# A graph network's front: neighbour sums first, node records later, flag in a register

## The chip, the cores and the metric

One core of one Trainium2 chip. The metric is the device time of one execution in microseconds; of several runs the median counts.

## The reference, cut to what matters

```python
x = _layernorm(x + L0(x, adj, rel_pair_index, Wq, bq, Wk, bk))   # x: 1354 x 512, adj: 0/1, about 5 neighbours a row
x = _layernorm(x + L1(x, adj, W, a1, a2, W1, b1, W2, b2, W3, b3, W4, b4))

# L0: scores are 0 but on the listed edges that adj has; the diagonal is 1e-7
att = ((q[sub] * k[obj]).sum(-1) / sqrt(64)); scores[:, sub, obj] = att
scores = where(adj, scores, -inf); attn = softmax(scores); return attn.sum(heads) / 8 @ x
# L1: graph attention over the neighbours, then four dense layers
Wh = x @ W; e = leaky_relu(Wh@a1 + (Wh@a2).T); att = softmax(where(adj, e, -9e15)); h = elu(att @ Wh)
return relu(relu(relu(h @ W1.T + b1) @ W2.T + b2) @ W3.T + b3) @ W4.T + b4
```

Of 10,000 listed pairs only a few are neighbours. So a row of L0 is the mean of its neighbours, but for at most 128 rows with such an edge ("slots"), which are worked out apart.

## The kernel before, in words

N = 1354 rows stand in NT = 11 tiles of 128 partitions. The program is `front`, then `layer1_sparse`, each a block in which the five engines run their own instruction lists, tied by semaphores; a block ends with a barrier. Then every engine loads a flag (L185, `load_flag`) and branches over a dense version, which these inputs don't need.

`front` does this for each tile t. Vector turns the adjacency rows (`adjt`, two buffers) into bf16 codes without the diagonal (`mask_code`, L841) and lists the up to 16 neighbours (`neighbours`, L848 to L861: keys, four MAX8, merges, a count). PE transposes the codes (`flip`, L594), Scalar copies them from PSUM to `near0` (`turn`, L450). PE sums over the neighbours (`mix`, L633): `x` is split into three bf16 parts (`xpart`, made by Scalar's and Vector's casts, L521, L524, L1045, L1048), and each of three passes of 11 products adds one part in bank `Y`. Scalar keeps the sum in `ybuf` (`keep_y`, L491) and stores it. Vector adds the own row and takes the statistics (`residual`, L867), Scalar and Vector make the norm (`deviation`, `finish_norm`, `apply`, L467), SyncE stores the row (`store_x1`, L343). PE transposes it (`turn_x`, L649), Scalar copies (`keep_flip`, L472), PE multiplies by `wcat` (`wh`, L655: 8 float32 products of 264 columns, two instructions each), Scalar copies that (`record`, L497) and SyncE stores it as the node's record in `node_records` (`store_record`), from which layer 1 gathers. Scalar also makes the tile's slot masks (`slots_of`, L477, L1092 to L1096), after PE's `first_slots` (L599).

The order is written out by hand, in a loop over s = 1 to 10 on each engine. In step s, PE does the sum of tile s and at its end the record of tile s - 1. In steps 3 to 6 it also transposes the query and key weights (`turn_weights`, L623).

The edge chain: Vector computes an index for each listed pair (L818 to L828), GpSimd fetches adj there, with 79 indirect DMAs of 128 elements (L404, `got`). Then: `meet`, `columns` and `places` (a rank for each hit), one-hot matrices (`one_hots`, L911, three buffers) and `pick` (L682), which puts the hits in slots; `slot_ends`, gathers of the rows of both ends (L413), `spread_keys`, `unique_slots`, `same_rows` (duplicates), `turn_rows` and `queries` (L709), `attend`, `spread_scores`, `top_scores`, the exponential (L572), `shares`, `own_rows`, `slot_rows` (L994 to L1001, with a root on Scalar between), transposes and a last `project`, and two indirect DMAs (L428, L434) that overwrite the slots' rows in `x1_rows` and `node_records`. Before the change, the steps 8 to 10 hold the first half of this chain. `make_tables` (L733) and `fill_tables` turn the neighbour lists into the lists of gathers of layer 1.

Layer 1 gathers records by GpSimd (L1587), weighs and sums them (L1730, L1880) and runs the dense layers (L1845, L1915).

## Time and profile before

| | us |
|---|---|
| median of 3 runs | 398.49 (395.99 to 399.55) |
| profiled execution | 392.72 |
| its span, first to last instruction | 391.1 |
| busy: PE, Vector, Scalar, GpSimd | 313.6, 271.2, 165.9, 201.4 |
| mean granted clock of TensorE | 0.924 |
| front, until layer 1's first instruction | 224.8 |

All times in the text are us from the span's start. The profiled execution's own time is 1.6 us over its span. In the rows PE is TensorE's matmul, PEld its weight load, DVE VectorE, ACT ScalarE, POOL GpSimd, SPq SyncE's queue. A row of a timeline may hold several instructions of one line (xcount), and its us run from the start of the first to the end of the last.

### The profile page before, as it was taken

The numbers are of one execution on the slowest core, as the hardware profiler recorded it, in microseconds if no ns is written. First come the engines' busy times: TensorE is split into PE (matmuls) and PEld (weight loads), VectorE is DVE, ScalarE is ACT, GpSimd is POOL, SyncE is SP. The second block draws the span as 40 slices with busy tenths as digits, with TensorE's granted clock in tenths as the row PEclk, the third lists the DMA queues.
The fourth block names the chain that finished last, engine by engine and source line by source line (L and its number), as shares of the span: only waits on it lengthen the run. The fifth ranks groups of instructions, "written<-read, shape, count | busy, mean of one in ns | idle before, by whom it ended". The sixth has DMA issues, their size and how long they took to land. (4 is left out here: it accounts for less than half of the span.)

```text
span 391.1 us, 5419 instructions
## 1 busy us (share of the span) xinstructions
PE 313.6 (80%) x1858; PEld 194.7 (50%) x1858; DVE 271.2 (69%) x660; ACT 165.9 (42%) x362; POOL 201.4 (52%) x169
## 2 busy tenths in 40 slices
PE   0469999999999999798754578298999899999940
PEld 0146456656655666553534353145645565564620
DVE  7895887458546867885874365777676989885680
ACT  2674775567475635260353051042434415144310
POOL 3687788788778700300101178888887886100110
PEclk9999999999999999999985657588999999999995
DMA  8975252333143211230240066665766656300330
GB/s 275 238 246 153 89 183 77 111 127 125 57 153 127 84 67 57 79 128 4 83 148 5 10 147 172 185 175 185 192 196 163 177 166 164 108 27 16 120 151 22
DMA packets 27070, 48.82 MB, mean 125 GB/s; under 512 B 10400, under 2 KB 11445, under 8 KB 27035
## 3 DMA queue, kind: packets, MB, share of 16 engines
q1 hardware_dynamic: 17150, 26.59, 20.8%
q0 software_dynamic: 8192, 18.96, 18.1%
q10 hardware_dynamic: 1692, 2.85, 1.9%
q8 instruction: 16, 0.26, 0.3%
q14 instruction: 20, 0.16, 0.1%
HBM read 37.08 MB, written 11.71 MB: 125 GB/s over the span
## 5 line engine op out<-in xcount | busy, mean ns | idle before, releaser
L404 POOL DMA_INDIRECT got<-in_adj,eidx x79 | 97.7, 1237 | 31.1 <-issue 23.8
L1587 POOL DMA_INDIRECT g_G<-node_records,nbr x64 | 87.8, 1373 | 21.5 <-issue 18.8
L1880 PE MATMUL Zg<-g_G,g_slots 128*128 128x512 f32 x128 | 60.4, 624 | 6.2 <-DVE g_G L1730 6.2
L655 PE MATMUL WP<-wcat,xT 128*128 128x264 f32 x176 | 42.0, 392 | 6.0 <-ACT xT L472 6.0
L1880 PEld LDWEIGHTS Zg<-g_G,g_slots 128*128 128x128 f32 x128 | 25.5, 202 | 34.4 <-issue 31.0
L655 PEld LDWEIGHTS WP<-wcat,xT 128*128 128x128 f32 x176 | 32.6, 190 | 12.9 <-ACT xT L472 7.9
L633 PE MATMUL FY<-mlpn,near 128*128 128x512 bf16 x121 | 31.7, 400 | 5.9 <-ACT mlpn L521 4.3
L1730 DVE TENSOR_TENSOR g_G<-g_G,g_wgt 128x3072 f32<-128x3072 f32 (+2 forms) x12 | 36.0, 2996 | 0.6 <-ACT g_wgt L1635 0.6
L867 DVE SCALAR_TENSOR_TENSOR nodes<-nodes,scale,ybuf 128x512 f32<-128x512 f32 x11 | 8.3, 753 | 34.4 <-ACT ybuf L491 34.4
L1621 ACT ACTIVATE g_o<-MPg,bias 128x256 f32<-128x256 f32 (+1 forms) x30 | 13.4, 455 | 42.3 <-PE MPg L1845 42.3
L633 PE MATMUL FY<-xmid,near 128*128 128x512 bf16 x121 | 28.3, 382 | 0.0
L633 PE MATMUL FY<-xlo,near 128*128 128x512 bf16 x121 | 27.9, 379 | 0.0
L1596 POOL TENSOR_TENSOR stat<-stat,g_half 128x1 f32<-128x1 f32 (+1 forms) x4 | 3.3, 826 | 41.9 <-DVE stat L1754 41.9
L1845 PE MATMUL MPg<-g_encT,w1T 128*128 128x256 f32 (+1 forms) x96 | 22.2, 388 | 0.9 <-ACT g_encT L1626 0.7
L633 PEld LDWEIGHTS FY<-mlpn,near 128*128 128x128 bf16 x121 | 12.0, 105 | 20.7 <-ACT mlpn L521 8.4
L1915 PE MATMUL OPg<-w4T,g_o 128*128 128x512 f32 x44 | 20.0, 595 | 0.5 <-ACT g_o L1621 0.5
L491 ACT COPY ybuf<-FY 128x512 f32<-128x512 f32 x11 | 6.4, 583 | 32.0 <-PE FY L633 32.0
L1845 PEld LDWEIGHTS MPg<-g_encT,w1T 128*128 128x128 f32 x96 | 17.8, 202 | 3.8 <-ACT g_encT L1626 0.9
L594 PE MATMUL MT<-identb,codes 128*128 128x128 bf16 x121 | 9.7, 236 | 12.5 <-DVE codes L841 12.5
L467 ACT ACTIVATE nodes<-nodes,stat 128x512 f32<-128x512 f32 x11 | 8.9, 812 | 25.1 <-DVE stat L883 25.1
L852 DVE MAX8 cand<-keys 128x8 f32<-128x339 f32 (+3 forms) x44 | 19.3, 500 | 0.4
L633 PEld LDWEIGHTS FY<-xlo,near 128*128 128x128 bf16 x121 | 11.8, 99 | 13.9 <-issue 0.6
(324 smaller groups left out, 585.1 us busy)
## 6 DMA issues: line engine op xcount, KB each, us to landing
adjt<-in_adj SPq DMA_DIRECT2D x10, 677.0 KB, 4.4
node_records<-recb SPq DMA_DIRECT2D x10, 264.0 KB, 2.2
adj_x_rows<-ybuf ACTq DMA_DIRECT2D x10, 256.0 KB, 2.0
x_rows<-nodes SPq DMA_DIRECT2D x10, 256.0 KB
g_x<-x_rows SPq DMA_DIRECT2D x10, 256.0 KB, 3.0
nodes<-in_x SPq DMA_DIRECT2D x2, 1024.0 KB, 8.1
out<-g_x SPq DMA_DIRECT2D x1, 2048.0 KB
got<-in_adj,eidx POOLq DMA_INDIRECT x79
```

Of the source, the lines that this page charges most:

```text
L404: nc.gpsimd.indirect_dma_start(out=got[:, e:e + 1], out_offset=None, in_=adj.rearrange("a (b k) -> (a b) k", k=1), in_offset=bass.Indirect ...
L467: nc.scalar.activation(nodes[:, t, :], nodes[:, t, :], ACT.Identity, scale=stat[:, 3, t:t + 1], bias=stat[:, 2, t:t + 1]).then_inc(normed, 1)
L594: last = nc.tensor.transpose(MT[:, j * P:(j + 1) * P], codet[t % 2][:, j * P:(j + 1) * P], identb[:, :])
L633: last = nc.tensor.matmul(Y[:, :], near0[t % 2][:, j, :], xpart[n][:, j, :], start=(j == 0 and n == 0), stop=(j == NT - 1 and n == 2))
L655: last = nc.tensor.matmul(WP[:, half, 0:HR], rows[:, f, :], wcat[:, f, half * HR:(half + 1) * HR], start=(f == 0), stop=(f == FT - 1))
L852: top8 = nc.vector.max(cand[0:rows, 8 * k:8 * k + 8], keys[0:rows, c0:c1])
L1587: nc.gpsimd.indirect_dma_start(out=G[t % 3][:, c, :], out_offset=None, in_=v["rec_dram"], in_offset=bass.IndirectOffsetOnAxis(ap=nbr[:, t, ...
L1621: nc.scalar.activation(dst, MP[:, m[0] % 2, 0:w], ACT.Relu, bias=bias[:, b:b + 1]).then_inc(mm_used, 1)
L1730: TT(g, g, wgt[t % 2][:, c0:c1, :].rearrange("p c (h d) -> p c h d", d=1) .to_broadcast([P, c1 - c0, HEADS, DK]), ALU.mult).then_inc(prod_ ...
L1845: last = nc.tensor.matmul(MP[:, m[0] % 2, 0:w], l, r, start=(n == 0), stop=(n == len(terms) - 1))
L1880: last = nc.tensor.matmul(Z[:, t % 2, :], slots[t % 2][:, c, :], G[t % 3][:, c, 0:D], start=(c == 0), stop=(c == chunks(t) - 1))
L1915: last = nc.tensor.matmul(OP[:, t % 2, :], o3[:, f, j * P:(j + 1) * P], w4T[:, f, :], start=(f == 0), stop=(f == 1))
```

## The change

The first loop does all the neighbour sums. Only in four of its steps (`LATE`) does it also make a record, of tiles 0 to 3; those of 4 to 10 come after the last sum and alternate on PE with the edge chain, which has left the loop. Tiles 0 and 1 (`FIRST`) are summed in float32 from `nodes`, with masks in `near32`, over the room of the query weights, whose load now waits for these two sums. From tile 4 on even records use the bank of the flips (`MT`), odd ones `WP`, and odd ones from 3 on a second buffer `xTb`. The bias loads go from SyncE's queue to Scalar's, GpSimd's three iotas ahead of the gathers, the edge indices behind Vector's first code. `top_scores` adds the penalty straight to the scores. Scalar loads its function tables with small activations of their own. The dense weights' loads wait for the last sum and alternate with the last records' stores. Each engine loads the flag into a register within layer 1's block, once it is made, and layer 1's block ends without GpSimd's drain. The diff, cut to its core:

```diff
-        (flag,) = load_flag(nc, flags[0:1, 1:2])
-        with nc.If(flag == 0):
+        with nc.If_cmp(fits, 0, "IS_EQ"):
...
+        FIRST = 2
+        LATE = {2: 0, 5: 1, 8: 2, 10: 3}
...
+        MF = MT[:, :].bitcast(F32)
+        banks = lambda t: ([MF[:, 0:512], MF[:, 512:1024]] if t > 3 and t % 2 == 0 and t < NT
+                           else [WP[:, 0, :], WP[:, 1, :]])
+        rowsT = lambda t: xTb if t >= 3 and t % 2 else xT[:, :, :]
...
         @block.sync
             load_adj(0)
+            load_x(0)
+            load_x(1)
+            load_adj(1)
+            load_x(2)
...
+            load_adj(3)
+            sp.wait_ge(y_full, FIRST)
             for k, name in enumerate(("Wq", "Wk")):
...
-            for s in range(1, NT + 1):
-                store_x1(s - 1)
-                if s >= 2:
-                    store_record(s - 2)
+            store_x1(0)
+            for s in range(FIRST, NT):
                 if s + 2 < NT:
                     load_adj(s + 2)
-            load_dense_weights(v, sp, w_in)
-            store_record(NT - 1)
+                store_x1(s - 1)
+                if s - 1 in LATE:
+                    store_record(LATE[s - 1])
...
         @block.scalar
+            turn(0)
+            degrees(0)
+            for t in range(8):
+                cast_high(t)
+            score_weights()
+            cast_middle(0)
+            turn(1)
+            cast_middle(1)
+            keep_y(0)
...
+            for s in range(FIRST, NT):
+                if 3 <= s - 1 <= 6:
+                    keep_weights(s - 4)
+                slots_of(s - 2)
+                if s - 1 in LATE:
+                    record(LATE[s - 1])
                 deviation(s - 1)
+                if s in LATE:
+                    keep_flip(LATE[s])
+                    apply(s - 1)
+                    keep_y(s)
+                if s + 1 < NT:
+                    turn(s + 1)
+                    degrees(s + 1)
+                if s not in LATE:
                     apply(s - 1)
+                    keep_y(s)
+            keep_flip(4)
+            slots_of(NT - 2)
+            record(3)
+            keep_flip(5)
             deviation(NT - 1)
+            record(4)
             apply(NT - 1)
+            load_table(ACT.Exp)
+            slots_of(NT - 1)
+            keep_flip(6)
+            record(5)
...
         @block.tensor
+            def mix_whole(t):
+                pe.wait_ge(near0_ready, t + 1)
+                for j in range(NT):
+                    if t == 0 and j % 4 == 0:
+                        pe.wait_ge(x_in[j // 4], 32 if j // 4 == len(TG) - 1 else 16)
+                    last = nc.tensor.matmul(Y[:, :], near32[t][:, j, :], nodes[:, j, :], start=(j == 0),
+                                            stop=(j == NT - 1))
...
+                    if t == 0 and j == 8:
+                        flip(1)
+                    if t == 1 and j in (2, 4, 6, 8):
...
+                        turn_w(j // 2 - 1)
+                last.then_inc(y_full, 1)
...
+            mix_whole(0)
+            pe.wait_ge(y_kept, 1)
+            mix_whole(1)
+            flip(2)
+            pe.wait_ge(blk_ready, 5)
+            first_slots(0)
             weight_sums()
-            mix(0, 2)
-            for s in range(1, NT):
+            for s in range(FIRST, NT):
                 pe.wait_ge(y_kept, s)
+                mix(s, 0)
                 first_slots(s - 1)
-                mix(s, 0)
+                if s in LATE:
+                    turn_x(LATE[s])
+                mix(s, 1)
+                if s + 1 < NT and s not in LATE:
+                    flip(s + 1)
+                mix(s, 2)
                 if 3 <= s <= 6:
                     turn_weights(s - 3)
...
+                if s + 1 < NT and s in LATE:
                     flip(s + 1)
+                if s == NT - 1:
+                    turn_x(4)
+                if s in LATE:
+                    wh(LATE[s])
+            first_slots(NT - 1)
+            columns()
+            turn_x(5)
+            places()
+            wh(4)
+            pick(0, 3)
+            turn_x(6)
+            wh(5)
+            pick(3, 6)
+            turn_x(7)
+            wh(6)
+            pick(6, len(EC))
+            turn_x(8)
+            wh(7)
+            spread_keys()
+            turn_rows()
+            spread_unique()
+            queries()
+            turn_x(9)
+            wh(8)
+            spread_scores()
+            turn_x(10)
+            wh(9)
+            make_tables()
             own_rows()
-            make_tables()
+            wh(10)
...
         @block.vector
             mask_code(0)
+            edge_indices()
             dve.wait_ge(revn_ready, 1)
             neighbours(0)
+            mask_code(1)
+            for t in range(NT):
+                cast_rest(t)
+                if t >= 1:
+                    cast_low(t - 1)
+                if t == 3:
+                    residual(0)
+                if t == 4:
+                    finish_norm(0)
+                    mask_code(2)
+            cast_low(NT - 1)
+            neighbours(1)
+            for s in range(FIRST, NT):
                 residual(s - 1)
                 if s + 1 < NT:
                     mask_code(s + 1)
+                finish_norm(s - 1)
                 neighbours(s)
+            meet()
+            column_sums()
+            residual(NT - 1)
+            place_edges()
+            one_hots(0, 3)
+            finish_norm(NT - 1)
+            one_hots(3, len(EC))
+            list_rows()
+            slot_ends()
+            unique_slots()
+            same_rows()
+            row_degrees()
             attend()
...
     (top_scores)
                     link(TT(t8[:, half, :], bank[:, :].rearrange("p (h s) -> p h s", s=P),
-                            same[:, :].rearrange("p (h s) -> p h s", h=1).to_broadcast([P, HEADS // 2, P]), ALU.mult))
-                link(TT(t8[:, :, :], t8[:, :, :], wide(penal[:, :]), ALU.add))
+                            penal[:, :].rearrange("p (h s) -> p h s", h=1).to_broadcast([P, HEADS // 2, P]), ALU.add))
...
     (layer1_sparse)
-        block = ctx.enter_context(nc.Block())
+        block = ctx.enter_context(nc.Block(no_gpsimd_drain=True))
...
-            TT(flags[0:1, 1:2], cnt3[:, 0:1], cnt3[:, 2:3], ALU.mult)
+            TT(fit, cnt3[:, 0:1], cnt3[:, 2:3], ALU.mult).then_inc(flag_ready, 1)
+            dve.wait_ge(flag_ready, 1)
+            dve.reg_load(fits[mybir.EngineType.DVE], fit)
```

## Rows read from the trace of the kernel before

**Rows 1.** windows by stage: us, busy us (count) by engine, granted clock, DMA share, GB/s

```profile
66.00:79.50 13.50, 12.89 (x75) 8.40 (x74) 8.19 (x24) 8.33 (x21) 10.76 (x10) 1.00 0.34 111
...
184.00:200.00 16.00, 10.93 (x46) 7.66 (x46) 12.40 (x30) 8.23 (x17) 0.99 (x1) 1.00 0.43 133
...
200.00:212.00 12.00, 5.16 (x134) 4.05 (x134) 5.96 (x17) 3.83 (x9) 0.00 (x0) 0.58 0.05 16
...
235.00:262.00 27.00, 17.70 (x137) 9.37 (x137) 18.16 (x41) 4.61 (x9) 22.24 (x16) 0.73 0.66 183
```

**Rows 2.** timeline of one step: start, us, engine, line, operation, count

```profile
74.24 0.58 ACT L491 COPY ybuf<-FY 128x512 f32<-128x512 f32 x1 [2.39 <-PE FY L633]
...
74.86 0.76 DVE L867 SCALAR_TENSOR_TENSOR nodes<-nodes,scale,ybuf 128x512 f32<-128x512 f32 x1 [4.89 <-ACT ybuf L491]
...
75.71 1.34 ACT L450 COPY near<-MT 128x1408 bf16<-128x1408 bf16 x1
...
75.86 3.83 PE L655 MATMUL WP<-wcat,xT 128*128 128x264 f32 x16 [0.61 <-ACT xT L472]
...
80.71 0.18 ACT L477 COPY ell<-FMI 128x1 f32<-128x1 f32 x1
...
83.35 0.84 ACT L1096 ACTIVATE slotT<-dist 128x768 bf16<-128x768 f32 x1
...
83.52 0.08 DVE L861 DVE_READ_ACCUMULATOR there<-ell,ones 128x1 f32 x1
...
87.86 0.58 ACT L491 COPY ybuf<-FY 128x512 f32<-128x512 f32 x1 [2.37 <-PE FY L633]
```

**Rows 3.** timeline, the start and the first product of tile 3

```profile
10.13 0.20 DVE L828 CAST eidx<-ef 128x79 int32<-128x79 f32 x1
...
39.47 0.58 ACT L491 COPY ybuf<-FY 128x512 f32<-128x512 f32 x1 [2.23 <-PE FY L633]
...
66.05 2.54 PE L633 MATMUL FY<-mlpn,near 128*128 128x512 bf16 x11
```

**Rows 4.** timeline of the tail

```profile
177.20 3.60 PE L709 MATMUL FPB<-turned,natural 128*128 128x512 f32 x8
...
180.90 0.69 DVE L951 TENSOR_TENSOR natural<-FPA,rest 128x512 f32<-128x512 f32 x1 [4.34 <-PE FPB L709]
...
183.21 0.58 ACT L491 COPY ybuf<-FY 128x512 f32<-128x512 f32 x1 [9.26 <-PE FY L633]
...
184.07 1.22 DVE L956 TENSOR_TENSOR d<-ident,c 128x1024 f32<-128x1024 f32 x1
...
191.04 1.22 DVE L967 TENSOR_TENSOR d<-d,penal 128x1024 f32<-128x1024 f32 x1
...
194.46 1.28 ACT L572 ACT_TABLE_LOAD   x1
...
203.19 0.69 DVE L994 TENSOR_TENSOR natural<-FPA,natural 128x512 f32<-128x512 f32 x1
...
211.55 0.55 DVE L1001 TENSOR_SCALAR natural<-natural,c 128x512 f32<-128x512 f32 x1
...
213.94 6.29 PE L655 MATMUL WP<-wcat,natural 128*128 128x264 f32 x16 [0.68 <-ACT natural L583]
...
220.81 0.19 ACT L499 COPY esd<-WP 128x16 f32<-128x16 f32 x1
...
224.82 0.24 POOL L1581 IOTA g_rows<- 128x128 f32 x1 [2.01 <-POOLq L210]
```

**Rows 5.** the lines of the gathers (L404) and adjacency loads (L338)

```profile
L404 POOL DMA_INDIRECT got<-in_adj,eidx x79: 992/997/2364, 11.3 to 130.7; - x79
...
DMA to landing us min/median/max: 4.0/4.4/13.6
```

**Rows 6.** waits of SyncE over the span, and DMA queues of 386.3 to 392

```profile
SPq L1527 <- DMA out<-g_x: 4.7, 1, 4.7
...
q14 instruction: 6, 0.05, 3.2%
```

More of the change, by code:

```diff
@@ new lines, in score_weights @@
+            def score_weights():
+                act.wait_ge(bias_full, 1)
+                act.wait_ge(blk_set, 1)
+                for k in range(2):
+                    for r in range(2):
+                        at, src = r + HEADS * k, 45 + FT * k
+                        nc.scalar.copy(ablkf[r * DK:(r + 1) * DK, at:at + 18 * (FT - 1) + 1:18],
+                                       MI[r * DK:(r + 1) * DK, src:src + FT]).then_inc(blk_ready, 1)
+                nc.scalar.copy(bias[:, 0:13], MI[:, 32:45]).then_inc(blk_ready, 1)
@@ L540, in _ @@
+            deviation(0)
+            keep_turned_w(0)
+            cast_middle(4)
+            apply(0)
+            keep_turned_w(1)
+            cast_middle(5)
+            cast_middle(6)
+            keep_turned_w(2)
+            cast_middle(7)
+            keep_turned_w(3)
+            cast_middle(8)
+            keep_y(1)
+            turn(2)
+            cast_middle(9)
+            cast_middle(10)
+            degrees(2)
             act.wait_ge(sums_full, 1)
@@ L650, in turn_x, with project @@
                 last.then_inc(tx_full, 1)
-            def project(rows):
+            def project(rows, t):
                 for half in range(2):
                     for f in range(FT):
-                        last = nc.tensor.matmul(WP[:, half, 0:HR], rows[:, f, :], wcat[:, f, half * HR:(half + 1) * HR],
+                        last = nc.tensor.matmul(banks(t)[half][:, 0:HR], rows[:, f, :], wcat[:, f, half * HR:(half + 1) * HR],
                                                 start=(f == 0), stop=(f == FT - 1))
```

311 lines of the change are left out of this document (132 added, 179 removed).

## The prediction, made before the change was run

> **What bounds the kernel now.** I read the windows by stage first [rows 1]. The span falls into two programs run one after the other: the front (first layer, until 224.8 us) and the sparse second layer (224.8 to 391.1). The change reorders the front only, apart from the flag. From 66 to 79.5 us TensorE is busy for 12.89 of 13.5, so here PE is the bound; from 184 to 200 it is 10.93 of 16, and from 200 to 212 it is 5.16 of 12 at a mean of 0.58 of the clock. Then the timeline of one step [rows 2]: the step from one kept neighbour sum (`ybuf`, 74.24) to the next (87.86) takes 13.62 us, and the node's record (`WP<-wcat,xT`, 3.83 us) stands between the two sums. Scalar's slot mask takes 80.71 to 84.19, 3.48 us; Vector's step is 74.86 to 83.60, 8.74 us, after which it idles some 5. So the step is PE's, and PE's step is three bf16 sums (7.1 us, a third being a row of 2.54 [rows 3] that overlaps its neighbour), one record with transposes (3.8 + 0.6, + 0.8 waiting for its copy), the flip of the mask (0.8) and small things. Last the timeline of the tail [rows 4]: the last sum is kept at 183.21 to 183.79 and the front still needs 41 us: two records, scores, softmax, tables, the changed rows, and the scatter.
>
> **The change, part by part.** All times are against the profiled execution: span 391.1 us, 392.72 us with what lies around it. The runs shown have a median of 398.49, 5.8 us above it; I add the difference found here to that median.
>
> *1. The start.* Tiles 0 and 1 are summed in float32 straight from `nodes`: 11 products of two instructions each at 3.60 / 8 = 0.45 us for the queries [rows 4], that is 9.5 to 9.9 us where three bf16 passes take 7.1. This is +2.5 us of PE for each of the two, but the first sum no longer waits for the casts, which it did until 39.47 [rows 3]. Vector codes tile 0 before the edge indices (ends about 8), PE flips, Scalar copies (1.34 [rows 2]) until 11, and the sum with the flip of tile 1 and the bias transpose runs until 22.2; kept at 22.8. The second, with four weight transposes of 0.6, runs until 35. What is late next is Vector. Its queue until the second candidate list is 6.3 (fills) + 1.6 (code) + 4.1 (indices, the last at 10.13 to 10.33 [rows 3]) + 4.3 (neighbours 0) + 1.6 + 22 casts of 0.69 + residual 1.9 + norm 1.2 + code 1.6 + neighbours 4.3 = 42.1, and with the stalls against Scalar's middle casts some 45. PE takes the first third of sum 2 at 39.6 and then waits, in `first_slots(1)`, for that list until 45. Sum 2 and record 0 end at 55.1, where the sum of tile 3 begins. Before, its first product stood at 66.05 [rows 3] with records 0 and 1 done. So 10.9 us gained, one record (some 4.4) postponed.
>
> *2. The short steps.* From there a step without a record is: sums 7.1, first slots 0.3, flip 0.8 = 8.2, then `keep_y`. Scalar in that step: flip landed at 6.1, copy 1.34, degrees 0.5, `apply` 0.8, `keep_y` 0.6, so 9.4. Vector's 8.7 fits under it. A step with a record (`LATE`) takes 12.6, and step 5 takes 13.9 because the two weight transposes (1.3) stand ahead of the flip. Steps 3, 4, 6, 7, 9 at 9.4 are 47.0; step 5 13.9; step 8 12.6; step 10 until its sum 8.2: 81.7. The last sum is full at 136.8, where before it was kept from 183.21 [rows 4]: 46 us earlier, with eight records still to do instead of two, and with the whole edge chain (placed inside steps 9 and 10 before) still to come.
>
> *3. The edge gathers.* Their indices are ready 2 us later (12.1 against 10.33), so the 79 gathers of `got`, which ran 11.3 to 131.7 [rows 5], end at about 134 and land by 136.5. That hides just under the last step (Vector's neighbours end near 136). If that cover is gone, every us counts, as `meet` is queued ahead of everything. The three iotas now go ahead of the gathers, into 7.3 us in which GpSimd idled: nothing.
>
> *4. The tail, walked.* PE: transposes 4 and record 3 to 141.2, columns, the wait for record 3 to be copied (Scalar has 3.48 us of slots first), places: 143.9; record 4 147.6; picks 0 to 2 149.6; record 5 153.9; picks 155.8; record 6 with its wait for a buffer 160.7; picks 163.3; record 7 167.6; keys 168.3; the two gathered rows land about 169.4; queries (2 x 3.6) 171.9 to 178.9; Vector's `attend` (180.90 to 185.29 before, 4.4 [rows 4]) 183.4; scores 185.4. In `top_scores` the two multiplies by `same` become adds of the penalty and the add of 1.22 us goes [rows 4]: 4.9 instead of 6.0, to 190.3. The exponentials have lost their table load of 1.28 (191.6), `shares` 3.7: 195.3. PE has meanwhile records 8 and 9 behind the queries and the tables, which now stand ahead of `own_rows` and wait for Scalar's Sqrt load: 196.7, `own_rows` 197.9. Vector's rows with the root 3.7 (8.9 before, 203.19 to 212.10, as Scalar had tables and a load of 1.28 ahead): 201.6. Transposes, copy, projection 3.8 (it was 6.29 at the low clock [rows 4]), copy 0.9: 208.1. Scatter to the next block as before, 221.0 to 224.8 [rows 4], 3.8: 211.9. Some sixty handshakes stand in this walk and I have rounded most of them away; I add 1.5: 213.4. The front is then 11.4 us shorter. Bounds: 15 if nothing is lost at the hand-overs; 4 if the waits come out as the former tail's did, whose PE was idle a third of the time.
>
> *5. The end.* The last store is issued at 381.12 and waited for 4.7 us [rows 6]; from 386.3 to 391.1, 4.8 us hold the block's barrier, the load of the flag on every engine and the branch. The loads go under other work. Before's rows don't show them singly: bounds 0 and 4.8, and also up to 1 us lost, since Vector now waits for its own flag amid the first gathers (it has 27 - 18.16 us idle there [rows 1]). I take 1.5, near the low end, since six fetches of instructions still lie in that stretch [rows 6] and the branch stays. The Trainium skill, "Runtime: NRT & Kernel Launch", section on instruction fetch mechanics, says that a taken branch to a target outside the window already fetched stops the engine for a fetch by DMA. By that rule nearly nothing of the 4.8 would go, by the bare reading of the loads most of it.
>
> *6. The second layer itself.* It starts on the same work. From 235 to 262 its rate is that of GpSimd's gathers (22.24 of 27 us busy) and PE runs at 0.73 of the clock there without being the bound. I take 0, with 2 either way.
>
> Sum: -11.4 - 1.5 = -12.9, rounded to -13: 379.7 against 392.72, and 385.5 against the median of 398.49.
>
> **The rivals.**
> *A, the adjacency rows become the bound.* Two buffers hold them, and a load waits for the keys of the tile two before. The loop is keys, issue and landing (0.45 + 4.4 [rows 5]), code 1.6, norm 1.2, keys 1.6: 9.3 to 9.5, no shorter than my short step. For it: no slack at all, and the first loads share the queues with 2 MB of query weights. Against it: record steps have 3 us of slack, and landing is 4.0 at best. If landings take 1.3 longer in the five short steps, 6.5 us go: -6.5, 392.0.
> *B, slower: the tail falls to the low clock.* Place: the eight records, queries and tables after the last sum. Price: 6.29 - 3.83 = 2.5 us for each record, 7 for the queries [rows 4]. It decides from five records at the low clock, or two and the queries, which eat the 13; with the queries and six records in it, 22 us: +9, 407.5. For it: in the former tail the clock fell at 202, after a stretch in which PE was busy 10.93 of 16 us in short pieces [rows 1], and here PE waits for picks, rows and copies. Against it: by my walk PE is busy over 90% from 137 to 200. The Trainium skill, "TensorE: Matmul & The Clock Gate", section on oscillation in real kernels, holds that matmul bursts with long waits between them fall back to the low clock time after time. By that rule the late part, from 196 on, would lose 2.5 in the projection too: 388.
> *C, the postponed work cancels the gain.* The last sum comes 46 us earlier but records and edge chain stand in one line, and each turns on Scalar's slot masks and copies. If each of the eight records costs 1.4 us more at its two copies than I walked, 11 us go: 396.5, no change that can be measured.
>
> **How the numbers follow.** Forecast as walked, 0.63; A 0.14; C 0.12; B 0.08; the rest, 0.03, is better than all this. The range runs from 379 (no loss at hand-overs and 4 us at the end) to 395.5, which takes in A and half of C. A measurement of this kernel can tell about 1% (4 us) from no change. Faster by over 1%: forecast, A, the rest and nothing of C and B: 0.80. Within 1%: C and a bit: 0.12. Slower: 0.08.
>
> **What would show it.** Right: `ybuf` kept first at about 23, the last at 137 to 140; short steps of 9.4 to 9.7 us; the second block's first instruction at 212 to 215; the exponential without a load ahead; projection near 3.8. Wrong: steps with Vector waiting for `adjt` (A); the granted clock under 1 between 140 and 200 (B); PE idle for over 12 us in that window waiting for Scalar's copies (C); Vector reaching the first steps much later than 45, which would shift everything one for one; the edge gathers landing after 138.

## The result and the profile after

The changed kernel takes 382.61 us (median of 4 runs, 378.79 to 385.65) where the kernel before takes 397.46 in the same runs (395.99 to 399.55): a ratio of 0.9584, 95% interval 0.953 to 0.9638. The ratio leaves out runs that lie over 1.5% above the fastest of their kernel, here 385.23 and 385.65, so it is lower than the quotient of the medians, 0.963. Forecast were 385.5, with 379 to 395.5 as the range. The profiled execution took 378.79 us with a span of 376.8, against 392.72 and 391.1.

Three points of time divide the gain. The second block's first instruction came at 224.82 [rows 4] and comes at 212.82: 12.0 us. From there to the issue of the last store it took 156.3 us and takes 155.05: 1.25. From that issue to the end it took 10.0 and takes 8.9: 1.05. The sum is the 14.3 us of the span.

The windows by stage of the changed kernel (busy us and count of PE, weight loads, DVE, ACT, POOL; granted clock, DMA share, GB/s):

```profile
64.10:72.80 8.70, 8.65 (x55) 4.88 (x55) 7.82 (x23) 7.31 (x17) 7.08 (x6) 1.00 0.49 166
...
103.10:111.70 8.60, 7.88 (x42) 4.12 (x44) 7.56 (x22) 5.43 (x12) 6.77 (x7) 1.00 0.51 143
...
137.90:160.00 22.10, 19.63 (x136) 17.38 (x135) 11.51 (x34) 13.64 (x32) 0.00 (x0) 1.00 0.26 81
160.00:180.00 20.00, 17.52 (x89) 12.12 (x88) 9.38 (x29) 3.76 (x10) 3.98 (x4) 0.91 0.42 135
180.00:212.80 32.80, 23.02 (x208) 17.58 (x206) 22.00 (x51) 8.29 (x24) 2.55 (x2) 0.90 0.07 26
```

The first two windows are short steps, with PE busy 8.65 of 8.70 us (two weight transposes are in it) and 7.88 of 8.60; a step took 13.62 [rows 2]. The last three are what follows the last sum. It is 75 us long, since eight records and the whole edge chain now stand there, but PE works in 60 of them, at 0.90 of the clock or more. Before, PE worked 5.16 of 12 us at 0.58 in that part [rows 1].

The timeline of the start, for PE and then for Vector:

```profile
24.54 2.84 PE L705 MATMUL FY<-nodes,natural 128*128 128x512 f32 x6 [0.68 <-ACT ybuf L509]
...
36.98 5.08 PE L674 MATMUL FPA<-ablk,turned 128*128 128x16 f32 x32 [0.19 <-ACT turned L532]
42.29 4.14 PE L695 MATMUL FY<-mlpn,near 128*128 128x512 bf16 x10 [0.22 <-issue]
46.28 0.38 PE L660 MATMUL FMI<-count,before 128*128 128x1 f32 x2
...
56.19 1.03 PE L695 MATMUL FY<-mlpn,near 128*128 128x512 bf16 x4
```

```profile
46.15 0.08 DVE L951 DVE_READ_ACCUMULATOR there<-ell,ones 128x1 f32 x1
```

Tile 3's sum begins at 56.19, where it began at 66.05 [rows 3]. No wait of PE shows before the first slots (L660, 46.28). But they begin 0.05 us after Vector's list is done (46.23), and the work ahead of them runs at the lower level of the clock: the score weights' sums take 5.08 us, the first third of tile 2's sum 4.14 us where the same row usually takes 2.32. In three of the kernels below (experiments 1, 2 and 8) the clock stayed high there. This is the same place in `both_in_two`, with its windows:

```profile
40.31 2.32 PE L696 MATMUL FY<-mlpn,near 128*128 128x512 bf16 x10
45.80 0.58 PE L661 MATMUL FMI<-count,before 128*128 128x1 f32 x2 [3.17 <-DVE there L952]
```

```profile
40.30:42.50 2.20, 2.19 (x10) 0.87 (x9) 2.20 (x3) 2.13 (x10) 1.77 (x2) 1.00 0.02 1
...
46.00:50.50 4.50, 4.50 (x14) 2.28 (x15) 4.25 (x12) 0.98 (x3) 3.58 (x4) 0.50 1.00 344
```

There PE stands for 3.17 us until Vector's list comes, and the low clock follows behind the wait. In all thirteen executions of the changed kernel and its variants the first slots start 0.13 or 0.14 us after Vector's last instruction for the list starts, wherever that lies between 45.66 and 50.63. So Vector's list is what sets this point.

The timeline of Vector around the step of tile 9, and the line of SyncE for the same rows:

```profile
116.78 0.65 DVE L928 MEMSET codes<- 64x704 uint32 x1 [0.20 <-issue]
122.81 1.56 DVE L931 SCALAR_TENSOR_TENSOR codes<-adjt,offd 74x1354 bf16<-74x1354 f32 x1 [5.38 <-DMA adjt<-in_adj]
```

```profile
112.00 0.27 SPq L343 DMA_DIRECT2D adjt<-in_adj  x1
```

Tile 10 has 74 rows. Its 391 KB were issued at 112.00 and Vector could begin at 122.81, 10.8 us later. In the midst of this the DMA engines are almost idle, and they were in the kernel before, where the same transfer was issued at 134.82 and nothing waited for it. The windows of both (the changed kernel first):

```profile
118.00:122.00 4.00, 2.79 (x15) 1.20 (x13) 0.00 (x0) 0.51 (x4) 3.02 (x4) 1.00 0.15 54
...
138.00:141.00 3.00, 3.00 (x20) 1.78 (x18) 0.44 (x2) 0.43 (x2) 0.00 (x0) 1.00 0.13 52
```

The transfer runs at some 50 GB/s with a DMA share of 0.13 to 0.15, so traffic of others does not hold it up. The neighbour sums were kept at 103.12, 111.71, 129.29 and 137.88, so the step that waited took 17.6 us, the one behind it 8.6.

The tail, for PE, ACT and DVE, each in order of time:

```profile
171.52 4.04 PE L788 MATMUL FPA<-turned,natural 128*128 128x512 f32 x8 [0.25 <-ACT natural L625]
...
196.51 2.05 PE L801 MATMUL FPA<-natural,eqm 128*128 128x512 f32 x2
...
203.99 3.83 PE L734 MATMUL WP<-wcat,natural 128*128 128x264 f32 x16 [0.88 <-ACT natural L642]
```

```profile
190.37 1.06 ACT L631 ACTIVATE d<-d 128x1024 f32<-128x1024 f32 x1
...
191.56 1.28 ACT L554 ACT_TABLE_LOAD   x1
...
192.96 0.53 ACT L636 COPY adjt<-FMI 128x468 f32<-128x468 f32 x1
```

```profile
194.75 0.49 DVE L1078 TENSOR_SCALAR natural<-natural,c 128x512 f32<-128x512 f32 x1
...
201.71 0.55 DVE L1092 TENSOR_SCALAR natural<-natural,c 128x512 f32<-128x512 f32 x1
```

The exponential has no load ahead of it, and the projection runs at 3.83 us instead of 6.29 [rows 4]. Between the gain (ends 195.24) and the product that needs it (196.51) PE makes the last of the tables, which stand ahead of it and wait for Scalar's copies; the first of these copies (192.96) stands behind the root's load (191.56 to 192.84).

The waits of SyncE (total, times, longest):

```profile
SPq L1622 <- DMA out<-g_x: 4.7, 1, 4.7
```

The last store is waited for 4.7 us as before [rows 6]. It was issued at 367.87, so some 3.8 us are left behind its landing, where 4.8 were.

### The profile page after: what moved, and what is told of

The parts are those of the page before. It is cut to its first block and busy times, and to the rows that moved or that the text cites. A ratio compares the mean times of both kernels' runs of the same rounds, so it can differ in the third digit from the quotient of the medians.

```text
span 376.8 us, 5379 instructions
## 1 busy us (share of the span) xinstructions
PE 316.8 (84%) x1827; PEld 196.8 (52%) x1836; DVE 270.3 (72%) x659; ACT 167.0 (44%) x364; POOL 198.7 (53%) x169
## 5 line engine op out<-in xcount | busy, mean ns | idle before, releaser
L422 POOL DMA_INDIRECT got<-in_adj,eidx x79 | 94.8, 1200 | 30.5 <-issue 23.8
L695 PE MATMUL FY<-mlpn,near 128*128 128x512 bf16 x90 | 23.1, 403 | 2.0 <-ACT ybuf L509 1.4
L705 PE MATMUL FY<-nodes,natural 128*128 128x512 f32 x44 | 22.6, 651 | 2.1 <-ACT natural L468 1.4
L931 DVE SCALAR_TENSOR_TENSOR codes<-adjt,offd 128x1354 bf16<-128x1354 f32 (+1 forms) x11 | 17.3, 1571 | 9.3 <-DMA adjt<-in_adj 9.3
L695 PE MATMUL FY<-xlo,near 128*128 128x512 bf16 x99 | 24.0, 393 | 0.0
L695 PE MATMUL FY<-xmid,near 128*128 128x512 bf16 x99 | 22.8, 379 | 0.0
L468 ACT COPY near<-MT 128x1408 bf16<-128x1408 bf16 x9 | 12.0, 1332 | 16.7 <-PE MT L653 15.3
L427 POOL DMA_INDIRECT natural<-in_x,slotidx x2 | 2.0, 998 | 32.2 <-DVE slotidx L1008 31.9
L1726 ACT COPY g_encT<-TRg 128x512 f32<-128x512 f32 x11 | 6.5, 586 | 25.0 <-PE TRg L1974 25.0
L938 DVE SCALAR_TENSOR_TENSOR keys<-adjt,revn 128x1354 f32<-128x1354 f32 (+1 forms) x11 | 17.2, 1565 | 0.0
```

The source lines that it names most:

```text
L422: nc.gpsimd.indirect_dma_start(out=got[:, e:e + 1], out_offset=None, in_=adj.rearrange("a (b k) -> (a b) k", k=1), in_offset=bass.Indirect ...
L695: last = nc.tensor.matmul(Y[:, :], near0[t % 2][:, j, :], xpart[n][:, j, :], start=(j == 0 and n == 0), stop=(j == NT - 1 and n == 2))
L705: last = nc.tensor.matmul(Y[:, :], near32[t][:, j, :], nodes[:, j, :], start=(j == 0), stop=(j == NT - 1))
L931: STT(codet[t % 2][0:rows, 0:N], adjt[t % 2][0:rows, :], 1.0, offd[0:rows, at:at + N], ALU.is_equal, ALU.mult, accum_out=degree[0:rows, t: ...
L938: STT(keys[0:rows, :], adjt[t % 2][0:rows, :], 0.0, revn[0:rows, :], ALU.is_gt, ALU.mult, accum_out=allsum[0:rows, t:t + 1]).then_inc(key_ ...
```

## The experiments

The executions of one kernel differ by several us, and the granted clock falls at different places in them. So each experiment is read from its profile at the point that it was made for, and from the medians beside that.

**1. The last adjacency rows in two transfers** (`last_rows_in_two`)

```diff
-                sp.dma_start(adjt[t % 2][0:rows, :], adj[t * P:t * P + rows, :]).then_inc(adj_in[t % 2], 16)
+                for r0, r1 in ((0, rows),) if rows == P else ((0, 64), (64, rows)):
+                    sp.dma_start(adjt[t % 2][r0:r1, :], adj[t * P + r0:t * P + r1, :]).then_inc(adj_in[t % 2], 16)
...
-                dve.wait_ge(adj_in[t % 2], 16 * (t // 2 + 1))
+                dve.wait_ge(adj_in[t % 2], 16 * (t // 2 + 1 + (t == NFULL)))
```

> The changed kernel, but the last tile's 74 adjacency rows come as two transfers, of 64 and of 10 rows. In the changed kernel Vector waits 5.38 us for these rows in step 9 (issued 112.00, code at 122.81) and that step takes 17.6 us from kept sum to kept sum. Theory 1: the one transfer of 74 rows is slow in itself (it took 10.4 us where the transfers of 128 rows took about 4.9), so in two pieces it lands in about 5: the wait goes, step 9 takes 12.6 to 13 us, the span is 4 to 5 us shorter (about 372.3 of 376.8). Theory 2: the loop of keys, load and code is the limit, or the queues are busy there: the transfer lands as late as before, the span stays within 1 us of 376.8.

Measured: 379.12 us, ratio 0.9512 (0.9445 to 0.9578), span 376.9. The timelines of DVE and SyncE:

```profile
119.26 0.65 DVE L929 MEMSET codes<- 64x704 uint32 x1 [0.20 <-issue]
120.05 1.57 DVE L932 SCALAR_TENSOR_TENSOR codes<-adjt,offd 74x1354 bf16<-74x1354 f32 x1
```

```profile
114.47 1.12 SPq L344 DMA_DIRECT2D adjt<-in_adj  x2
```

The same bytes, issued at 114.47, no longer make Vector wait, and the step takes 12.1 us instead of 17.6. So the delay was in how 74 rows are transferred, not in the traffic around them. From tile 2's sum to the last one it is 80.5 us instead of 85.9. The span did not follow. In this execution the step of tile 2 was 2.9 us longer (PE waited for Vector's list at the high clock and went on at the low one, as shown for `both_in_two`), the stretch behind the last sum took 76.8 us instead of 74.9 (record 6 ran at the low clock, 5.42 us for 3.73), and the second layer took 156.3 us. The median of the runs is 3.5 below the changed kernel's, but two of the latter's four runs were as fast (378.79 and 379.98): the wait is shown to go, a gain in the time is shown only with experiment 8.

**2. Records ahead of the edge chain** (`records_before_chain`). In PE's and Scalar's order records 4 to 8 stand in one row, and columns, places and picks come behind them; records 9 and 10 stay where they were. Scalar's part of the last tile's norm and its last slot masks also come behind record 8, and the stores are moved to match.

```diff
-            columns()
             turn_x(5)
-            places()
             wh(4)
-            pick(0, 3)
             turn_x(6)
             wh(5)
...
+            columns()
+            places()
+            pick(0, 3)
+            pick(3, 6)
+            pick(6, len(EC))
             spread_keys()
```

> The changed kernel, but records 4 to 8 are all made ahead of the edge chain's PE part instead of alternating with it (Scalar's and SyncE's order to match). Theory 1: alternating is what hides the records, because PE waits for Vector, Scalar and DMAs between the chain's steps: PE's work of the five records, 5 x 4.3 = 21.5 us, comes on top of a chain that then has its waits uncovered again, less what Vector does ahead; the span grows by 10 to 16 us, and PE's idle time in the tail grows by as much. Theory 2: the gain is the shorter step alone, and the place of the records makes no difference, since PE has the same work: span within 3 us of 376.8.

Measured: 405.52 us, ratio 1.0163 (1.0079 to 1.0247): slower than the kernel before, by 0.8 to 2.5%. The last sum was kept at 140.48, the second block began at 238.93, 98.5 us later instead of 74.9. Its windows:

```profile
165.00:180.00 15.00, 8.98 (x75) 7.59 (x74) 8.71 (x24) 4.41 (x11) 0.00 (x0) 0.83 0.23 73
180.00:195.00 15.00, 7.56 (x50) 5.78 (x50) 6.69 (x24) 4.55 (x10) 4.00 (x4) 0.50 0.33 108
```

Theory 1 holds and named too little: 23.5 us. Stripped of records, the chain leaves PE idle for 40 to 50% of these windows, and the clock is at its lower level (0.50, 1.2 GHz) for the whole second one. In the three windows of the changed kernel's tail above, where records and chain alternate, it is 0.90 or more. So the alternation hides the records' time, and it goes with the higher clock; how much of the 23.5 us is the clock and how much the uncovered waits is not separated. The Trainium skill, "TensorE: Matmul & The Clock Gate", section on oscillation in real kernels, describes bursts with waits between them as falling back to the low clock; these windows agree.

**3. Edge indices ahead of the first codes** (`indices_first`)

```diff
-            mask_code(0)
             edge_indices()
+            mask_code(0)
```

> The changed kernel, but the edge indices stand ahead of tile 0's code on Vector, as before the change (the float32 sums stay). Theory 1: the start is bound by Vector's whole queue up to the second neighbour list (46.2 us), not by when the first sum starts: the first sum is kept 3.5 to 4 us later (27.5 instead of 23.9), Vector's list ends 0 to 2 us later, span +0 to +2. Theory 2: the start is bound by PE's chain of the two float32 sums: the whole front is 3.5 to 4 us later, span 380.5.

Measured: 384.47 us, ratio 0.9669 (0.9579 to 0.9759), span 382.9. The whole front is later, as Theory 2 has it, and by more than it asked for: 4.5 to 5.0 us, from the first kept sum (28.39) to the second block (217.86). Its timelines of DVE and PE:

```profile
28.50 0.69 DVE L1136 TENSOR_TENSOR xlo<-rest,xmid 128x512 bf16<-128x512 f32 x1 [4.90 <-ACT xmid L541]
```

```profile
41.47 4.63 PE L674 MATMUL FPA<-ablk,turned 128*128 128x16 f32 x32 [0.19 <-ACT turned L532]
46.31 4.47 PE L695 MATMUL FY<-mlpn,near 128*128 128x512 bf16 x10 [0.22 <-issue]
```

Vector does the same work in another order here, so if its queue alone were the bound, the list of tile 1 would be ready at 46.2 as before. It is ready at 50.7. Vector waits 4.90 us for Scalar's middle casts, and these stand in Scalar's queue behind the copy that waits for PE's flip of tile 1. That flip began at 25.80 here and at 21.32 in the changed kernel, and the last instruction of the list starts 24.83 us behind it in both, 22.1 of them Vector's own row of work with waits of 0.59 and 0.71 us only. So the start is bound in two parts: by PE's row of work from the first codes until the flip of tile 1, and from there by Scalar's copy and casts and Vector's queue until the list. What PE does in this second part is covered.

**4. The flag loaded at the end** (`flag_loaded_last`): the branch reads the flag with a load on every engine behind the second layer, as before; `no_gpsimd_drain` is kept.

```diff
-        with nc.If_cmp(fits, 0, "IS_EQ"):
+        (flag,) = (nc.values_load(flags[0:1, 1:2], min_val=0, max_val=1),)
+        with nc.If(flag == 0):
```

> The changed kernel, but the flag is loaded by every engine after layer 1's block, as before the change (the block still has no drain of GpSimd). Theory 1: the 1.0 us by which the stretch after the last store's landing shrank (4.8 to 3.8 us) is the loads: span +1.0, time the same as the changed kernel within what a run can tell. Theory 2: it was the drain that went: span within 0.3 of 376.8. Theory 3: the loads cost more than the ends of the spans show, since the second layer also got 1.3 us shorter: +2.

Measured: 385.58 us, ratio 0.9659 (0.9585 to 0.9732), span 385.2. The last store was issued at 375.49, so the end takes 9.7 us instead of 8.9. In the eight other kernels here with the same end as the changed one it takes 8.9 to 9.5 us, so the loads are worth some 0.2 to 0.8 us there. Of the rest of the longer span 1 us lies ahead of the last sum, 4 us lie in the tail of the front, where the clock fell in the queries, and 2.7 in the second layer, for which the other kernels here needed 155.1 to 156.9 us and this one 157.7. The first two lie ahead of the place where the flag is made. Whether some of the last is a price of the loads, as Theory 3 asks, stays open: the kernel before, which loads the flag last too, needed 156.3.

**5. No tables loaded ahead** (`no_tables_ahead`)

```diff
-            load_table(ACT.Exp)
...
-            load_table(ACT.Sqrt)
```

> The changed kernel without its two one-element activations ahead of the exponential and of the last square root, so that each table is loaded where its function is met. Theory 1 (the loads ahead take two loads off the tail's chain, at the changed kernel's 1.28 us each): a table load stands between the top scores and the exponential and another ahead of the last square root, the second block starts about 2.5 us after the changed kernel's 212.8, and the span is 2 to 3 longer, about 379.5. Theory 2 (the loads lie in waits in either place): the second block starts within 0.5 us of 212.8 and the span stays within 1 of 376.8.

Measured: 380.61 us, ratio 0.9586 (0.9538 to 0.9633), span 377.5. From the last sum to the second block it is 74.6 us, against 74.9: Theory 2 by its number, but not for its reason. The timelines of ACT and PE:

```profile
190.81 1.28 ACT L630 ACT_TABLE_LOAD   x1
192.10 1.06 ACT L630 ACTIVATE d<-d 128x1024 f32<-128x1024 f32 x1
193.06 0.21 ACT L631 ACTIVATE c<-c 128x24 f32<-128x24 f32 x1
193.18 0.53 ACT L634 COPY adjt<-FMI 128x468 f32<-128x468 f32 x1
...
197.30 1.28 ACT L637 ACT_TABLE_LOAD   x1
```

```profile
197.01 2.08 PE L799 MATMUL FPA<-natural,eqm 128*128 128x512 f32 x2
```

The exponential's load does make it 1.3 us later. But the root's load now comes behind the copies of the tables, and the first copy stands at 193.18, only 0.22 later than with both loads ahead, though this front runs 0.46 late. In the changed kernel the root's load (191.56 to 192.84) held up the first table copy, PE's next tables, and with them the slots' own rows. The gain was not what PE waited for. One load's gain and the other's cost cancel.

**6. Only the root's load behind the tables** (`root_load_later`): the second line of that diff alone.

> The changed kernel without the one-element square root behind the exponential; the other load ahead stays, so the square root's table is loaded behind the three copies of the tables. Theory 1 (the run without both showed one load's gain and the other's cost cancel: the exponential's own load cost the Vector engine 1.26 us, and the square root's stood ahead of the first table copy, 191.56 to 192.85): the first table copy begins 1.4 us sooner behind the exponential, the slots' own rows begin when the gain is there, near 195.3 instead of 196.5 with the front otherwise equal, and the second block comes 1.0 to 1.3 us sooner after the last sum: 73.7 instead of 74.9. Theory 2 (both loads lay in waits): 74.9 as before, within 0.3.

Measured: 382.28 us, ratio 0.961 (0.9547 to 0.9672), span 380.9. The timeline of PE:

```profile
196.89 2.08 PE L800 MATMUL FPA<-natural,eqm 128*128 128x512 f32 x2 [0.25 <-DVE natural L1077]
198.76 5.70 PE L733 MATMUL MT<-wcat,xT 128*128 128x264 f32 x16
```

The own rows now wait for the gain, as Theory 1 has it, and they begin 5.89 us after the tables do instead of 7.12: 1.2 us. This did not arrive at the end. Record 10 behind them ran at the low clock (5.70 us for 4.32 in the changed kernel), and the queries had too (5.61 for 4.04), so the tail is 76.9 us. The local gain is shown, a gain in the time is not.

**7. The last store in two** (`last_store_in_two`)

```diff
-            sp.dma_start(out[NFULL * P:N, :], x1[0:LAST, NFULL, :]).then_inc(stored, 16)
-            sp.wait_ge(stored, 16 * len(norms))
+            for r0, r1 in ((0, 64), (64, LAST)):
+                sp.dma_start(out[NFULL * P + r0:NFULL * P + r1, :], x1[r0:r1, NFULL, :]).then_inc(stored, 16)
+            sp.wait_ge(stored, 16 * (len(norms) + 1))
```

> The changed kernel with the store of the last tile's 74 output rows given as 64 and 10 rows. Theory 1 (a transfer of 74 rows of one tile goes badly over the queues, as the adjacency rows of the last tile did, 10.4 against 4.9 us): the wait for the last store falls from 4.7 to between 2.5 and 3.5 us, the span by 1 to 2, to about 375. Theory 2 (the 4.7 us are the fixed time of a store of any shape, and a second one is issued 0.3 later): the wait stays at 4.5 to 5 and the span within 0.5 of 376.8 or 0.3 above it.

Measured: 379.24 us, ratio 0.957 (0.952 to 0.9619), span 374.7. Its waits of SyncE:

```profile
SPq L1622 <- DMA out<-g_x: 1.3, 1, 1.3
```

From the issue of the store to the end it is 6.65 us (374.7 - 368.05) instead of 8.9, so 2.3 us, more than Theory 1 asked for. The wait for one store of 74 rows, 4.7 us, had stood in the profile of before [rows 6]; it was not the fixed price of a store. No other engine works there, and the windows of the wait show the rate, first in the changed kernel, then here:

```profile
368.20:372.80 4.60, 0.00 (x0) 0.00 (x0) 0.00 (x0) 0.00 (x0) 0.00 (x0) 0.50 0.10 33
...
368.40:371.00 2.60, 0.00 (x0) 0.00 (x0) 0.00 (x0) 0.00 (x0) 0.00 (x0) 0.50 0.24 58
```

The Trainium skill, "DMA: Bandwidth & Descriptors", section "Why a DMA increments its semaphore by 16 and not by 1", says that a copy issued by SyncE or Scalar is shared out over the largest number of DMA engines up to 16 that divides its row count: by that rule 74 rows go over 2, 64 over 16 and 10 over 10. Both experiments with 74 rows agree, with codes that waited 5.38 us and then not at all, and 4.7 against 1.3 us; and a DMA share of 0.10 to 0.15 is about 2 engines of 16.

**8. Both splits** (`both_in_two`): the diffs of 1 and 7 together.

> Both splits at once: the last tile's adjacency rows and its output rows as 64 and 10. If the two stretches are apart and each does what it did alone, the span is that of the run with the adjacency rows in two, less what the last store gives: 375 to 377, and the median of the runs 377 to 379; tile 10's codes wait under 1.5 us for their rows, the step of tile 9 takes about 12 us in place of 17.6, and the second block starts near 211. If the step of tile 9 stays at 17.6, the cause found for it was not the one.

Measured: 374.39 us (370.88 to 376.55), ratio 0.9382 (0.9332 to 0.9431), span 373.9. The sums of tiles 9 and 10 were kept at 126.27 and 134.85, the step of tile 9 took 12.1 us, and the last store was waited for 1.3. On the same chip `last_store_in_two` has 379.24 and `changed_again` (experiment 9) 381.88, so the split of the adjacency rows is worth some 5 us in the time, and both together some 7.5. The profiled span moved by less, since here too the profiled execution had a slow step of tile 2.

**9. The changed kernel again** (`changed_again`), on the chip of experiments 5, 7 and 8.

> The changed kernel once more, beside the three others on one chip. Its first runs were 378.8 and 380.0 twice and 385.2 and 385.7 twice. Theory 1 (the difference lies in where the clock falls in an execution): the runs spread again over 4 us or more and the median lies between 379 and 386, and the stretch of the tail shows another clock than before where it is long. Theory 2 (the difference lay in the chip): the runs agree within 1.5 us.

Measured: 381.88 us (381.33 to 384.94), ratio 0.9635 (0.9583 to 0.9687), span 379.8. The spread is 3.6 us, but three of the four runs agree within 0.7. The span is 3.0 us longer than in the first profile, and no one place has it: 0.8 us by the last sum, 0.4 from there to the second block, 1.5 in the second layer, 0.3 at the end. Neither theory is shown by that. What follows for the other experiments is the measure: a difference of under 3 us in a single span says nothing, and the point of the edit has to be read.

**10. Another bank for the sums of tiles 8 and 10** (`second_sum_bank`)

```diff
-                    last = nc.tensor.matmul(Y[:, :], near0[t % 2][:, j, :], xpart[n][:, j, :],
+                    last = nc.tensor.matmul(bank[:, :], near0[t % 2][:, j, :], xpart[n][:, j, :],
...
-                pe.wait_ge(y_kept, s)
+                if s == 8:
+                    pe.wait_ge(wqk_used, 8)
+                pe.wait_ge(y_kept, s if s < 8 else s - 1)
```

(`bank` is `PA` for tiles 8 and 10, `Y` otherwise; the copy reads the same, and `places` waits for the last copy.)

> The changed kernel with the sums of tiles 8 and 10 in another bank than the others, so that TensorE doesn't wait for the copy of the sum before at steps 8, 9 and 10. Theory 1 (in a step the TensorE's queue is the bound, and its waits for the copy, 0.68 us each, are part of it): each of the three steps is up to 0.7 us shorter, the short step of tile 8 takes 8.0 to 8.2 in place of 8.6, and the last sum is kept 1 to 2 us sooner after tile 7's. Theory 2 (Vector's list of the tile before, which the first slots wait for, is as late): the steps stay at 8.6 to 8.75.

Measured: 381.99 us, ratio 0.9572 (0.9514 to 0.9629), span 379.7. The step of tile 8 took 8.2 us instead of 8.6, that of tile 10 took 7.7 instead of 8.6, and that of tile 9 18.2, because it ends with the wait for tile 10's rows whatever PE does. From tile 7's sum to the last it is 34.1 us instead of 34.8. PE's queue bounds a short step, as Theory 1 has it, and the copy's 0.7 us are in it, though the step of tile 8 gave only 0.4 of them. The last sum comes 0.7 us sooner after tile 7's and not the 1 to 2 expected, and the time shows no gain.

**11. One record behind the picks** (`record_after_picks`)

```diff
+            pick(6, len(EC))
             turn_x(7)
             wh(6)
-            pick(6, len(EC))
             turn_x(8)
```

> The changed kernel with one node record (tile 6's) moved from the midst of the picks to behind them, ahead of the next record. Theory 1 (a record among the picks holds up the edge chain by its 4.4 us of TensorE, and behind them it fills the 2.2 us in which TensorE waited for the gathered rows): the picks end about 5 us sooner, the turned rows are begun without a wait, and the second block comes 2 to 2.8 us sooner after the last sum: 72.1 to 72.9. Theory 2 (the records fill only waits of TensorE where they stand): no change, or later by up to 1 us, since the two records behind the picks now stand ahead of the keys' spread.

Measured: 378.71 us (376.61 to 381.65), ratio 0.9505 (0.9447 to 0.9563), span 379.1. Its timeline of PE:

```profile
157.62 0.60 PE L761 MATMUL FPB<-halves,hot 128*128 128x6 bf16 x7
158.07 1.10 PE L727 MATMUL WP<-ident,nodes 128*128 128x128 f32 x4
158.96 4.61 PE L734 MATMUL MT<-wcat,xT 128*128 128x264 f32 x10
...
170.50 0.60 PE L780 MATMUL FPA<-ident,natural 128*128 128x128 f32 x4
```

The picks end 4.9 us sooner, counted from the last sum, and the gathered rows are turned without the wait of 2.23 us. In the profiled execution the low clock took that back (transposes 1.10 for 0.6 us, and the record behind them 6.2 for 3.7), and the second block comes 75.9 us after the last sum, not 72.1 to 72.9. The median is 3.2 us below `changed_again` and 3.3 and 3.6 below experiments 10 and 6, which ran beside it, but the intervals of the ratios overlap: the local gain is shown, a gain in the time is likely and not shown.

**12. All five** (`all_five`): experiments 1, 6, 7, 10 and 11 in one kernel.

> The changed kernel with all five edits that did or showed something: tile 10's adjacency rows and its output rows as 64 and 10, the square root's table loaded behind the table copies, the sums of tiles 8 and 10 in another bank, and tile 6's record behind the picks. Theory 1 (each shortens another stretch, so they add up): from the kernel with both splits (a median of 374.4) the bank takes 1.3 to 2, the record 2 to 3 and the root up to 1.2, and the median is 368 to 371; the last sum is kept near 133, the second block starts near 207, and the last store is waited for 1.3 us. Theory 2 (TensorE is the bound of the whole front and its low clock comes back wherever a wait is left, so what one edit gives another takes): a median of 372 to 375.

Measured: 371.60 us (368.98 to 373.17), ratio 0.9318 (0.9266 to 0.9371). This is the best kernel found, 11 us below the changed one. It lies 0.6 over the end of Theory 1's range and 0.4 under Theory 2's. The windows of the profiled execution (span 371.3), and a line of Vector's timeline:

```profile
130.00:150.00 20.00, 17.95 (x115) 15.24 (x114) 11.82 (x37) 11.98 (x28) 2.09 (x2) 0.91 0.19 61
150.00:170.00 20.00, 18.25 (x99) 14.19 (x98) 7.67 (x28) 4.81 (x14) 4.00 (x4) 0.83 0.55 176
...
190.00:210.00 20.00, 13.55 (x55) 9.31 (x51) 12.31 (x32) 5.46 (x13) 3.86 (x4) 0.76 0.08 17
```

```profile
136.56 0.20 DVE L983 TENSOR_SCALAR met<-got 128x79 f32<-128x79 f32 x1 [3.60 <-DMA got<-in_adj,eidx]
```

The last sum is kept at 130.76, 7.1 us before the changed kernel's, and the last store is waited for 1.3. But the stretch to the second block is 77.3 us, not the 71 to 72 that the parts promise (74.9 less 1.2 and less 2 to 2.8). Two things take that back. The last list is done at 132.96 now, and Vector waits 3.60 us for the edge gathers, which end as late as ever: the cover that the prediction called thin is gone, and the columns begin 6.1 us behind the last sum, where it was 3.9. And the clock is 0.76 to 0.91 in these windows; record 6 behind the picks takes 6.1 us, as in experiment 11. Whoever goes on from here should look at the gathers first.

## Why the prediction was right, and where its steps were not

- **The total.** Forecast -13 against the profiled execution; measured -13.9. By medians -14.9 (397.46 to 382.61), by the ratio 4.2%, where the forecast's 13 of 398.49 are 3.3%. The front: -11.4 against -12.0. The end: -1.5 against -1.05. The second layer: 0 with 2 either way against -1.25, which the scatter of that stretch over the kernels here (155.1 to 156.9) covers.
- **The start: right within 1.1 us, and by its mechanism.** Tile 3 was to begin at 55.1 and began at 56.19; Vector's list of tile 1 was walked at 45 and was done at 46.23, and this is the difference. The walk has PE take the first third of sum 2 at 39.6 and then wait for the list. Three executions show just that (40.31, then 3.17 us of waiting). In the others the low clock stretched PE's work until the list was there, so that no wait shows; the walk had not counted on the low clock, and the slack before the list covered it. What the walk did not see is what follows a wait at the high clock: tile 2's sum then runs on at the low one, and its step takes 2.9 us more.
- **The short steps: the wrong engine, to the good.** Forecast was 9.4 us with Scalar's chain behind the flip as its last link; measured 8.6 to 8.75, with PE busy 8.65 of 8.70 in one and 7.88 of 8.60 in another, where the rest is the wait for the copy. The step of the prediction that failed is Scalar's chain as the last link. Experiment 10 confirms that PE's own queue sets the step. Five steps at 0.65 to 0.8 gave some 3.7 us more than walked.
- **The step with the last adjacency rows: 17.6 us from sum to sum, record and all, against 12.6.** This ate that gain. It is rival A's mechanism at one step and for another reason than A gave: not the traffic, but a transfer of 74 rows, with 10.8 us from its issue to Vector's start where the median to landing is 4.9. The prediction took the median of [rows 5] for every tile. The maximum of 13.6 there is not this transfer but the second load, issued at 3.75 into the crowded start; what could have warned is the low rate from 138 to 141, shown above. (The texts of experiments 1 and 7 call the 10.4 us of the changed kernel's second load the landing of the 74 rows; that landing is not recorded.) Vector waited for `adjt` in four other steps too, 3.9 us in all, which its slack covered. The last sum was kept at 137.88, where the walk has it full at 136.8: the 1.1 us of the start are all that is left over.
- **The edge gathers** were met at 139.15 behind the last list, not behind the gathers. The cover held, with the help of the step that came 5 us late; experiment 12 shows it gone, at a price of 3.60 us of waiting.
- **The tail: right almost by the point.** Queries at 171.5 (walked 171.9), the top scores done at 190.34 (190.3), the changed rows done at 202.26 (201.6), the second block at 212.82 (213.4). The link at the own rows was right too: the walk put the tables ahead of them, behind Scalar's load for the root, until 196.7, and they began at 196.51. Experiments 5 and 6 show what that order costs, some 1.2 us. So of the two loads ahead of their use, the change gains by one and loses by the other.
- **Rival B** came in part: its sign, a clock under 1 between 140 and 200, is there (0.91 from 160 to 180). By the rows at either level its price is small, some 2 us by my estimate (the gathered rows' transposes 1.11 and 1.06 for 0.60 each, queries 4.04 for 3.60, record 10 4.32 for 3.73), and the projection kept its 3.83. Experiment 2 shows it in full: with the records out of the chain the tail is 23.5 us longer, and the kernel is slower than before. The alternation is worth more than the whole change. **Rival C** did not come: PE idles 2.5 of 22 us in the first part of the tail.
- **The end.** The loads of the flag are worth some 0.2 to 0.8 us by experiment 4. The 4.8 us were mostly not they, as weighed. What was passed over is the wait of 4.7 ahead of it [rows 6], taken for given: half of it was the shape of one store.

Not settled: what makes the clock fall at one place in one execution and at another in the next, and whether the other stores of 74 rows (records, first layer's rows) cost anything; they weren't tried in two parts. Nor were the gathers started earlier.

## What to carry to other kernels

Fill an engine's waits on a dependent chain with work that has no deadline, in pieces that end when the chain returns; then look which pieces stand ahead of something ready, as the record among the picks did. An engine without idle time may still be waiting in effect: here PE's work, slowed by the low clock, filled the time until Vector's list, and the profile showed no wait. Look at the same place in several executions: whatever the clock did, PE went on 0.13 us behind the list. When one bound is taken away, look at what had been hidden behind it, as the edge gathers were. A transfer whose landing time stands far from the median of its line deserves a look at its shape before its neighbours are blamed.

## What the runs showed of the hardware

- A transfer of 74 partition rows is much slower than one of 64 and one of 10 together: the adjacency rows kept Vector waiting for 5.38 us or not at all, and the last store 4.7 or 1.3 us. Alone on the queues it moved 33 GB/s at a DMA share of 0.10.
- A table loaded ahead isn't free on its own engine: 1.28 us in Scalar's queue ahead of a copy that PE waits for cost some 1.2 us, about what the load ahead of the exponential saved.
- The granted clock was at its lower level behind a wait of 3.17 us (0.50 from 46.0 to 50.5 in `both_in_two`) and during and behind small products (0.50 from 40.3 to 45.8 in the changed kernel), and where it falls differs between executions that do the same work: 4.14 us or 2.32 for the first third of tile 2's sum, 5.70 in place of 4.32 for a record in experiment 6. This makes local gains of 1 us hard to see in the time.
